# AdaLN mixture and routed FFN: part of the second column block's products moved among the first block's, and the attention softmax laid on all partitions

### What does this kernel compute?

```python
# conditional 1x1 convolution, per batch b
h = gelu(embedding @ W0 + b0); h = gelu(h @ W1 + b1)
att = softmax(h @ W2 + b2)                      # [32, 8]
agg_w = einsum('bk,koi->boi', att, weight)      # [32, 128, 128]
agg_b = att @ bias_k                            # [32, 128]
c = einsum('boi,bih->boh', agg_w, x) + agg_b[:, :, None]
# routed FFN on c
base_out = einsum('bsd,od->bso', c, W_base) + b_base
weights = sparsemax(einsum('bsd,ed->bse', c, W_router) + b_router)
low = einsum('bsd,edr->bser', c, lora_A)
expert_out = einsum('bser,bse,ero->bso', low, weights, lora_B)
out = x + base_out + expert_out
```

### Which lines change?

Three matmul sets move. The products of chunks 0 and 1 of block 1 for batches 1 to 3 (18 matmuls of 512 columns) are issued right behind chunks 0 and 1 of block 0; their two weight tiles, 256 KB each, are loaded behind the block 0 tiles of the same chunks, and the pair load that brought them later is gone. Batch 0 of these chunks stays in its old place, as its bank serves the attention. In the last block, batch 2's mix product moves from the middle of batch 3 to behind batch 3's LoRA product, and VectorE's order at the end follows it.

The attention's last layer becomes a multiplication on VectorE and one TensorE product with ones, which sums over the partitions and leaves all logits on every partition. The softmax then runs on [128, 4, 8] tiles; the TensorE transpose and the product with a diagonal, the product that gave the mixed bias, and two copies are gone. bias_k is loaded transposed, 4 bytes at a time, and the mixed bias is a VectorE multiplication and sum. Eight chunks are loaded singly in place of six, one warm-up matmul is dropped, and several positions shift.

```diff
-SINGLES = 6
+SINGLES = 8
 PAIRS = CHUNKS // 2
 NP = NW // 2
-RING = 16
+RING = CHUNKS
 RPAIRS = RING // 2
+
+
+DUAL = 2
...
+def slot_of(g):
+    c = g % CHUNKS
+    if c >= CHUNKS - DUAL:
+        return c - (CHUNKS - DUAL)
+    return CHUNKS - DUAL + c if g >= CHUNKS and c < DUAL else c
+
+
+def pair_place(i):
+    return slot_of(2 * i) // 2
...
-PE_HIDDEN1, PE_HIDDEN2, PE_LOGITS, PE_TRANSPOSE, PE_SPREAD = 2, 3, 4, 7, 9
-ACT_GELU1, ACT_GELU2, ACT_EXP = 5, 6, 8
-DVE_MAX, DVE_NORM, DVE_DIAGONAL, DVE_COPIES = 7, 8, 9, 10
+PE_HIDDEN1, PE_HIDDEN2, PE_LOGITS = 2, 3, 6
+ACT_GELU1, ACT_GELU2, ACT_EXP = 6, 7, 11
+DVE_LAST_LAYER, DVE_MAX, DVE_NORM = 8, 10, 11
...
-AHEAD = [None, [3, 3, 4, 3, 3, 3, 4, 5], [5, 5, 5, 5, 5, 5, 5, 5], [5, 5, 5, 5, 5, 5, 5, 5]]
-
-PACK_AFTER, SMALL_AFTER, KERN_AFTER = 2, 4, 7
-LORA_AFTER, BIAS_AFTER = 10, 12
+AHEAD = [None, [3, 3, 4, 3, 2, 3, 4, 5], [5, 5, 5, 5, 5, 5, 5, 5], [5, 5, 5, 5, 5, 5, 5, 5]]
+
+PACK_AFTER, SMALL_AFTER, KERN_AFTER = 2, 3, 9
+BK_AFTER, LORA_AFTER, BIAS_AFTER = 9, 10, 12
...
-WARM_SMALL, WARM_UP = 4, 10
-
-
-LOW_AT, HWT_AT, MIX0_AT = 5, 8, [9, 10, 11, 13]
-MIX_AT = [2, 3, 4, 5]
+WARM_SMALL, WARM_UP = 4, 9
+
+
+LOW_AT, HWT_AT, MIX0_AT = 5, 9, [10, 11, 12, 12]
+MIX_AT = [3, 4, 5, 6]
 
 LAST_MIX_AT = {(0, 4): 0, (0, 7): 1, (0, 10): 2, (0, 13): 3}
 OWN_LORA_AT = {(1, 3): 0, (2, 3): 1, (3, 3): 2}
-OWN_MIX_AT = {(1, 7): 0, (2, 7): 1, (3, 7): 2}
+OWN_MIX_AT = {(1, 7): 0, (2, 7): 1}
...
+        def dual_item(c):
+            w, slot = WIDTH[1], slot_of(CHUNKS + c)
+            return w_first[:, c, 0:w], w_hi[:, slot, 0:w], w_lo[:, slot, 0:w]
...
+                elif i == PAIRS - 1:
+                    sp.wait_ge(chunk_used, 2)
...
+                    if u < DUAL:
+                        sp.dma_start(dual_item(u)[0], w_tiles[1][u, :, :]).then_inc(w_dual_in[u], 16)
...
-                    sp.dma_start(b2_bc[:, :], b2.partition_broadcast(BATCH)).then_inc(small_in, 16)
-                    sp.dma_start(bk[:, :], bias_k).then_inc(small_in, 16)
-                    sp.dma_start(brt_bc[:, :], b_router.partition_broadcast(P)).then_inc(small_in, 16)
+                    sp.dma_start(b2_row[:, :], b2.partition_broadcast(1)).then_inc(small_in, 16)
                 if u == KERN_AFTER:
                     sp.dma_start(kern[:, :, :], weight).then_inc(kern_in, 16)
-            for i in range(PAIRS, NP):
+            for i in range(PAIRS + 1, NP):
                 load_pair(i)
                 if i == LORA_AFTER:
                     sp.dma_start(b_raw[:, :], lora_b).then_inc(lora_in, 16)
+                if i == BK_AFTER:
+                    sp.dma_start(brt_bc[:, :], b_router.partition_broadcast(P)).then_inc(bk_in, 16)
+                    sp.dma_start(bk_t[:, :], bias_k.rearrange("k c -> c k"), allow_slow_non_contiguous=True).then_inc(bk_in, 16)
...
+            def hi_dual(c):
+                raw, hi, _ = dual_item(c)
+                act.wait_ge(w_dual_in[c], 16)
+                copy(hi, raw).then_inc(w_dual_hi, 1)
...
-                    act.wait_ge(att_dve, 1)
-                    nc.scalar.activation(lg[:, :], lg[:, :], ACT.Exp).then_inc(att_act, 1)
+                    act.wait_ge(att_dve, 2)
+                    nc.scalar.activation(lg[:, :, :], lg[:, :, :], ACT.Exp).then_inc(att_act, 1)
...
+            def lo_dual(c):
+                raw, hi, lo = dual_item(c)
+                dve.wait_ge(w_dual_hi, c + 1)
+                minus(lo, raw, hi).then_inc(w_dual_split, 1)
...
+            def last_layer():
+
+                dve.wait_ge(pack_in, 16)
+                dve.wait_ge(att_act, 2)
+                nc.vector.tensor_tensor(out=terms[:, :, :], in0=pack[:, CP_W2:CP_B0].unsqueeze(1).broadcast_to([P, BATCH, KERN]),
+                                        in1=hid[:, 1, :].unsqueeze(2).broadcast_to([P, BATCH, KERN]), op=ALU.mult).then_inc(soft_step, 1)
+                dve.wait_ge(soft_step, 1)
+                dve.wait_ge(small_in, 16)
+                nc.vector.tensor_tensor(out=terms[0:1, :, :], in0=terms[0:1, :, :],
+                                        in1=b2_row[:, :].unsqueeze(1).broadcast_to([1, BATCH, KERN]), op=ALU.add).then_inc(att_dve, 1)
...
+            def spread(rows):
+                return rows.unsqueeze(2).broadcast_to([P, BATCH, KERN])
...
+                logits = ps[:, 1, 0, 0:BATCH * KERN].rearrange("p (b k) -> p b k", k=KERN)
...
-                nc.vector.tensor_tensor(out=lg[:, :], in0=ps[0:BATCH, 1, 0, 0:KERN], in1=b2_bc[:, :], op=ALU.add)\
-                  .then_inc(soft_step, 1)
-                dve.wait_ge(soft_step, 1)
-                nc.vector.reduce_max(lgs[:, 0:1], lg[:, :], AX.X).then_inc(soft_step, 1)
+                nc.vector.reduce_max(lgs[:, 0, :], logits, AX.X).then_inc(soft_step, 1)
                 dve.wait_ge(soft_step, 2)
-                nc.vector.tensor_scalar(lg[:, :], lg[:, :], lgs[:, 0:1], None, ALU.subtract).then_inc(att_dve, 1)
+                nc.vector.tensor_tensor(out=lg[:, :, :], in0=logits, in1=spread(lgs[:, 0, :]), op=ALU.subtract).then_inc(att_dve, 1)
 
             def soft_norm():
                 dve.wait_ge(att_act, 3)
-                nc.vector.reduce_sum(lgs[:, 0:1], lg[:, :], AX.X).then_inc(soft_step, 1)
+                nc.vector.reduce_sum(lgs[:, 0, :], lg[:, :, :], AX.X).then_inc(soft_step, 1)
                 dve.wait_ge(soft_step, 3)
-                nc.vector.reciprocal(lgs[:, 1:2], lgs[:, 0:1]).then_inc(soft_step, 1)
+                nc.vector.reciprocal(lgs[:, 1, :], lgs[:, 0, :]).then_inc(soft_step, 1)
                 dve.wait_ge(soft_step, 4)
-                nc.vector.tensor_scalar(lg[:, :], lg[:, :], lgs[:, 1:2], None, ALU.mult).then_inc(att_dve, 1)
-
-            def att_diagonal():
-                dve.wait_ge(att_mm, 4)
-                nc.vector.tensor_copy(att_t[:, :], ps[0:KERN, 1, 0, 0:BATCH]).then_inc(soft_step, 1)
+                nc.vector.tensor_tensor(out=att_bc[:, :].rearrange("p (b k) -> p b k", k=KERN), in0=lg[:, :, :],
+                                        in1=spread(lgs[:, 1, :]), op=ALU.mult).then_inc(att_dve, 1)
+
+            def mix_bias():
+
+                dve.wait_ge(att_dve, 3)
+                dve.wait_ge(bk_in, 32)
+                nc.vector.tensor_tensor(out=terms[:, :, :], in0=att_bc[:, :].rearrange("p (b k) -> p b k", k=KERN),
+                                        in1=bk_t[:, :].unsqueeze(1).broadcast_to([P, BATCH, KERN]), op=ALU.mult).then_inc(soft_step, 1)
                 dve.wait_ge(soft_step, 5)
-                dve.wait_ge(consts, CONSTS)
-                nc.vector.tensor_tensor(out=att_d[:, :, :], in0=att_t[:, :].unsqueeze(2).broadcast_to([KERN, BATCH, KERN]),
-                                        in1=ident[0:KERN, 0:KERN].unsqueeze(1).broadcast_to([KERN, BATCH, KERN]),
-                                        op=ALU.mult).then_inc(att_dve, 1)
-
-            def att_copies():
-                dve.wait_ge(att_mm, 5)
-                nc.vector.tensor_copy(att_bc[:, :], ps[:, 1, 0, 0:BATCH * KERN]).then_inc(soft_step, 1)
-                nc.vector.tensor_copy(mixb[:, :], ps[:, 1, 1, 0:BATCH]).then_inc(soft_step, 1)
+                nc.vector.reduce_sum(mixb[:, :], terms[:, :, :], AX.X).then_inc(soft_step, 1)
...
-            for b in range(1, BATCH):
-                lo_u_last(b)
-                finish(LAST, b)
+            lo_u_last(1)
+            finish(LAST, 1)
+            lo_u_last(2)
+            lo_u_last(3)
+            finish(LAST, 2)
+            finish(LAST, 3)
...
+            def dual_chunk(c):
+
+                _, hi, lo = dual_item(c)
+                for i, (x_part, w_part) in enumerate(((x_hi, hi), (x_lo, hi), (x_hi, lo))):
+                    if i == 0:
+                        pe.wait_ge(w_dual_hi, c + 1)
+                    if i == 2:
+                        pe.wait_ge(w_dual_split, c + 1)
+                    for b in range(1, BATCH):
+                        mm(ps[:, 1, b, 0:WIDTH[1]], x_part[:, c, b * CH:(b + 1) * CH], w_part, start=c == 0 and i == 0, stop=False)
...
-                    pe.wait_ge(soft_step, 7)
+                    pe.wait_ge(att_dve, 2)
...
-                    pe.wait_ge(att_act, 2)
-                    mm(small[0:BATCH, 0:KERN], hid[:, 1, :], pack[:, CP_W2:CP_B0], start=True, stop=True).then_inc(att_mm, 1)
-                if q == PE_TRANSPOSE:
-                    pe.wait_ge(att_dve, 2)
-                    pe.wait_ge(consts, CONSTS)
-                    nc.tensor.transpose(small[0:KERN, 0:BATCH], lg[:, :], ident[0:BATCH, 0:BATCH]).then_inc(att_mm, 1)
-                if q == PE_SPREAD:
-                    pe.wait_ge(att_dve, 3)
-                    pe.wait_ge(small_in, 48)
-                    mm(ps[:, 1, 1, 0:BATCH], bk[:, :], att_t[:, :], start=True, stop=True)
-                    mm(small[:, 0:BATCH * KERN], ones_r[0:KERN, :].bitcast(F32), att_d[:, :, :].rearrange("k b n -> k (b n)"),
+                    pe.wait_ge(att_dve, 1)
```

(70 more changed lines are left out.)

### Where does the old version spend its time?

The page is one execution under the profiler, slowest core; times in us unless marked ns, Lnnn a source line. Parts: engine busy times, 40 slices in busy tenths (PEclk is TensorE's granted clock), DMA queues, the critical chain, the costliest instruction groups (busy, mean ns, idle before and its releaser), DMA issues.

```text
span 225.8 us, 2771 instructions; the slowest of 8 cores (224.4 to 225.8 us)
## 1 busy us (share of the span) xinstructions
PE 220.3 (98%) x1109; PEld 195.8 (87%) x1109; DVE 149.4 (66%) x197; ACT 69.9 (31%) x106; POOL 18.9 (8%) x20
## 2 busy tenths in 40 slices
PE   8899999999999999999999999999999999999993
PEld 6698889888888888888888888899999999999992
DVE  4368989968999986999757237175673509990101
ACT  3467566999101233150113111060121105000000
POOL 0010004200000330000070000000500000400000
PEclk9999999999999999999999999999999999999999
DMA  6999999980299635447343225541442325040000
GB/s 115 279 312 285 316 308 336 323 260 20 28 217 317 208 122 147 113 139 223 66 146 116 73 70 118 162 127 52 135 119 59 112 63 160 15 142 29 29 32 30
DMA packets 17509, 33.43 MB, mean 148 GB/s; under 512 B 1488, under 2 KB 10840, under 8 KB 17240
## 3 DMA queue, kind: packets, MB, share of 16 engines
q1 hardware_dynamic: 15768, 30.49, 46.6%
q10 hardware_dynamic: 1728, 2.75, 3.6%
HBM read 29.05 MB, written 4.19 MB: 147 GB/s over the span
## 4 chain that ended last, share of the span: by engine, by line
PE 94%; DMA 3%; SPq 1%; ACT 0%; issue 0%; DVE 0%
PE ps L702 31%; PE ps L704 30%; PE ps L703 30%; DMA res<-in_w_tiles 3%; PE ps L716 2%; SPq L271 0%; ACT w_hi L341 0%; DVE res L614 0%; ACT u_hi L341 0%; PE ps L805 0%; PE ps L833 0%; SPq L293 0%; PE ps L836 0%; PE ps L772 0%; PE ps L773 0%
## 5 line engine op out<-in xcount | busy, mean ns | idle before, releaser
L702 PE MATMUL ps<-w_hi,x_hi 128*128 128x512 f32 (+3 forms) x308 | 111.1, 361 | 0.1
L704 PE MATMUL ps<-w_hi,x_lo 128*128 128x512 f32 (+3 forms) x308 | 110.3, 358 | 0.0
L703 PE MATMUL ps<-w_lo,x_hi 128*128 128x512 f32 (+3 forms) x308 | 110.0, 357 | 0.0
L702 PEld LDWEIGHTS ps<-w_hi,x_hi 128*128 128x128 f32 x308 | 57.8, 188 | 6.3 <-issue 0.4
L704 PEld LDWEIGHTS ps<-w_hi,x_lo 128*128 128x128 f32 x308 | 57.8, 188 | 6.3
L703 PEld LDWEIGHTS ps<-w_lo,x_hi 128*128 128x128 f32 x308 | 57.8, 188 | 6.0
L341 ACT ACTIVATE w_hi<-w_raw 128x1024 fp32r<-128x1024 f32 (+3 forms) x33 | 30.2, 931 | 70.7 <-DMA w_raw<-in_w_tiles 46.2
L466 DVE TENSOR_TENSOR acc<-acc,w_raw 128x1024 f32<-128x1024 f32 (+3 forms) x29 | 30.8, 1061 | 15.6 <-DMA w_raw<-in_w_tiles 15.4
L439 DVE TENSOR_TENSOR w_lo<-w_raw,w_hi 128x1024 fp32r<-128x1024 f32 (+3 forms) x33 | 35.0, 1060 | 0.8 <-ACT w_hi L341 0.8
L335 POOL PARTITION_ALL_REDUCE wsum_bc<-wsum x5 | 17.7, 3549 | 164.9 <-DVE wsum L472 164.9
L439 DVE TENSOR_TENSOR u_lo<-ps,u_hi 128x1024 fp32r<-128x1024 f32 (+3 forms) x12 | 10.6, 911 | 24.7 <-ACT u_hi L341 24.7
(11 more groups left out here) (95 smaller groups left out, 123.5 us busy)
## 6 DMA issues: line engine op xcount, KB each, us to landing
w_raw<-in_w_tiles SPq DMA_DIRECT2D x14, 512.0 KB, 9.7
w_raw<-in_w_tiles SPq DMA_DIRECT2D x7, 384.0 KB, 3.9
x_raw<-in_x_t SPq DMA_DIRECT2D x5, 512.0 KB, 15.0
w_raw<-in_w_tiles SPq DMA_DIRECT2D x5, 456.0 KB, 13.9
w_raw<-in_w_tiles SPq DMA_DIRECT2D x7, 320.0 KB, 3.6
res<-in_x_rows SPq DMA_DIRECT2D x2, 1024.0 KB, 9.5
out<-res ACTq DMA_DIRECT2D x8, 256.0 KB, 2.9
x_raw<-in_x_t SPq DMA_DIRECT2D x6, 256.0 KB, 6.9
```

Of the source, the lines that this page charges most:

```text
L702: mm(dst, a_hi, m_hi, start=start, stop=False)
L703: mm(dst, a_hi, m_lo, start=False, stop=False)
L704: return mm(dst, a_lo, m_hi, start=False, stop=stop)
```

### What were the times without the change?

| | before |
|---|---|
| time, median of 3 (range) | 227.69 us (227.31 to 227.73) |
| the profiled execution's own time | 227.62 us |
| its span, slowest core (all cores) | 225.8 us (224.4 to 225.8) |
| PE busy | 220.3 us, 98% |
| PEld, DVE, ACT, POOL busy | 195.8, 149.4, 69.9, 18.9 us |
| granted TensorE clock, all cores | 0.998 to 1.000 |
| DMA share, 0 to 50 us | 0.73 in the first 10 us, then 0.97 to 0.99 |
| chain that ended last | PE 94%, DMA 3%, SyncE's queue 1% |

### Faster or slower?

New time over old: 0.9875, so faster.

| | before | after |
|---|---|---|
| time, median of 4 runs (range) | 227.66 us (227.31 to 227.73) | 224.75 us (224.38 to 225.08) |
| ratio, 95% interval | | 0.9875 (0.9855 to 0.9895) |
| profiled execution's own time | 227.62 us | 224.59 us |
| its span, slowest core (all cores) | 225.8 us (224.4 to 225.8) | 222.8 us (221.9 to 222.8) |

The account below looks back on a forecast made before the run. The prediction took TensorE to bound the kernel. Gains of 1.1 us at the front, 0.7 us in the attention and 0.3 us at the end summed to 2.1 us, giving 225.6 us, range 224.5 to 227.2 us.

Parts of the forecast that it names:

- The path: Whole kernel: TensorE bounds it, with 94% of the span in its chain; moved work pays only where TensorE idled.
- The front: Block 0's start: first chunk 0.4 us earlier, moved matmuls fill 0.92 us gap, 0.3 us new waiting; gain 1.1 us.
- The later loads: Loads behind the first moved set: delayed some 1.7 us, but TensorE's extra 3.9 us of work cover that.
- The attention: Small attention products in TensorE's stream: three stops become one, estimated at 0.35 us each; gain 0.7 us.
- The end: Kernel's end: moved mix product fills waits, last addition perhaps 0.4 us earlier, joint stores give some back; gain 0.3 us.
- The way to a slower kernel: At the mix product: attention or bias load delays mix 5 us more, TensorE waits 3 us; 228.8 us, slower 0.08.

### Why was the prediction right, and where a size was off?

The change gains 2.9 us (227.66 to 224.75 us, ratio 0.9875, 0.9855 to 0.9895); 225.6 us had been predicted, 2.1 us of gain. There are two main causes of about equal size. TensorE, 98% busy by the page, in fact waited for operands in its first seven chunks, and the 18 moved matmuls give it work there: with them put back, and the gelus placed so that they hardly hold TensorE up, the kernel takes 225.86 us, 1.1 us more (0.7 us by the mean spans of all executions). And the attention's four small products in three places, whose stationary operands fill only 4 or 8 rows or columns of the array, became one with a full operand: with the new attention alone the kernel takes 226.44 us, 1.3 us less than before on that chip (1.0 to 1.1 us by the mean spans). The rest is some 0.2 us at the end.

- **The path.** The prediction said that TensorE bounds the kernel, so that moved work pays only where TensorE idles, and removed work pays in full. That held: the 18 matmuls cost 4.16 us early and saved 4.09 us in the second block; by themselves they lose 0.07 us. It had put them at 3.9 us, from 0.217 us for each, and the count behind that took in matmuls that reach over the window's edges: they start every 0.227 us.
- **The front, 1.1 us predicted.** The way it works is right, and the size came out, in part by luck. The prediction took the 0.92 us that one core idles ahead of the second chunk as the gap; over the eight cores the idle there is 0.32 us in the mean, and four cores have none above 0.15 us. What it left out stood in for it: before, three cores also waited at chunk 6 for the low part of a pair of x chunks (0.23 to 0.50 us), five did in the kernel with the attention alone (up to 1.07 us), and the moved sets bridge that too. It expected 0.3 us of new waiting; one core has 0.40 us. The first chunk starts 0.37 us earlier, as predicted, but only 0.21 us earlier with the moved sets put back, although TensorE does the same up to there: the moment at which its clock rises to the higher level differs between cores and executions (about 4.3 to 7.5 us) and shifts this start.
- **The later loads.** They would run ahead of TensorE, the prediction said, and no new wait would come of their delay. Right: from chunk 7 on, the kernel after has no wait of TensorE for operands above 0.15 us on any core.
- **The attention, 0.7 us predicted.** This is the mis-sized term. It counted three stops before and one after, 0.35 us each. Two of the three were about that: the product of the logits cost 0.33 us and the transpose 0.29 us. The third place is two products one behind the other, with 8-row operands, and cost 0.75 us. And the new product, whose operand is full and has no idle ahead of it, costs 0.22 us and not 0.35. That makes 1.37 less 0.22, 1.15 us. (Each price is the time from the matmul ahead to the second one behind, less what it takes with nothing between.) Eight extra products with an 8-row operand cost 0.51 us each in a kernel of their own, eight with a full operand 0.18 us each, so the shape matters, but fewer products matter as much: at 0.22 us each, the three products fewer would account for some 0.66 us of the 1.15 (an estimate). Nor does every small product stop the stream, as the prediction had it: those of the hidden layers have full operands and no such idle.
- **The end, 0.3 us predicted.** Right: the stretch up to the last matmul is 0.46 us shorter, and the two last stores, now together, give 0.24 us back, 0.22 us in sum. No kernel tried this part alone. With the new attention alone, and so the old end, the stretch from the first mix product is as long as before (156.20 us); with the moved sets put back and the new end it is as short as after (155.68 us).
- **The way to a slower kernel.** It had the mix ready at 61.5 us, with 2 us of slack. The mix was ready at 59.6 us and used at 63.1 us, 3.5 us of slack. Block 0 did end 1.6 us later, but VectorE began the sum at 54.0 us, as before at 53.9: earlier, ScalarE's products with the attention had held up the copy that goes ahead of it until 50.9 us, so TensorE's later end cost nothing. The 4-byte bias load took 13.8 us from issue to landing, and nothing waited for it.

The sum of the terms as measured, by mean spans: 1.5 us ahead of chunk 7 (0.2 of it the product of the logits, the rest the moved sets with the earlier start of the first chunk), 1.0 behind it, 0.2 at the end, less 0.07: 2.7 us.

What is not settled: with six single chunks in place of eight the kernel took 226.19 us, 1.4 us more (0.9 us by the mean spans). Some 0.3 us of it are lost ahead of chunk 7, where three cores wait 0.2 to 0.5 us for the first weights, and some 0.5 us lie behind the last addition, in the last stores. What makes these slower is open. The prediction gave eight singles no worth of their own.

### What carries over to other kernels?

A page that shows TensorE 98% busy can still hide waits for operands at the start: compare, core by core, when the same chunk starts, and look for work that needs nothing new to put there. A gap read on one core is not the gap of the kernel; take the mean over the cores, and price a change of 1 us from several executions. Work moved into such a hole pays the hole's length and not its own; a position elsewhere (here a gelu) may lean on it, so after undoing such a move look for the next wait before pricing it. Price a small product in a dense stream from the matmul ahead of it to the second one behind it, and not by the idle in brackets. Then leave out what can be left out, and give what stays a full stationary operand where it would have few rows: here 0.18 us against 0.51 us each for 8 rows. For 4 columns (0.33 us against 0.22) and for a 4 by 8 transpose (0.29) there is less to gain.

### What did the runs show of the hardware?

- A product with an 8-row stationary operand waited 0.31 us ahead of its weight load and cost 0.51 us in all; one with 128 rows, the same 32 moving columns and the same type cost 0.18 us.
- The same idle of 0.31 us stands ahead of a product with a 128 by 4 operand and ahead of a transpose with a 4 by 8 operand, which cost 0.33 and 0.29 us from the matmul ahead to the second one behind; by that measure the 8-row product costs 0.53 us and the full one 0.22 us.
- TensorE began at its lower clock level, a 512 column matmul every 0.43 us, and rose to the higher one, every 0.23 us, at another moment on each core and in each execution. In the kernel after the nine warm-up matmuls took 3.39 us on core 7 and 4.15 us on core 1, and the product of the second hidden layer started at 19.46 and at 20.34 us, although every core runs the same program and neither had waited for operands. On core 4, which had waited 0.40 us, it started at 20.84 us.
- Stationary operands of 128 rows and columns changed with every matmul without a gap: their loads of 0.19 us lay under the matmul ahead, and 512 columns took 0.227 us from start to start.
